# New orders of independent work on all engines, and six matmuls with unread results, in an attention and expert kernel

### Which function is being tuned?

```python
ln = layernorm(latents, ln_l_g, ln_l_b)        # latents = layernorm(x)
kv = concat([layernorm(ctx) @ Wkv.T, ln @ Wlkv.T], axis=1)
qn = rmsnorm(ln @ Wq.T, qn_g) * SCALE
kn = rmsnorm(k, kn_g)
attn = softmax(where(full_mask, einsum('bhid,bhjd->bhij', qn, kn), -max))
x = x + einsum('bhij,bhjd->bhid', attn, v) @ Wo.T + bo
# then, on xs = layernorm(x):
dist = sqrt(|xs - centroid|^2);  w, sel = top_k(dist, 2);  w = softmax(w)
out = sum over the 2 chosen e of w_e * ((silu(xs @ Wg[e] + bg[e]) * (xs @ W1[e] + b1[e])) @ W2[e] + b2[e])
x = x + out
```

### What was edited?

On GpSimd, VectorE, ScalarE and TensorE pieces of the body of a batch change places; no piece is added or left out there. On VectorE the third and fourth maximum move ahead of pieces for the next batches, the layer norm of batch `f` (`dve_xz`, `dve_cn`) moves from the first half of the body to the second, and `dve_centre` moves to the end. On GpSimd `pool_rms(p, n, 1)` and `pool_rstd3` come before `pool_rstd1`. Ahead of the bodies, TensorE gets six matmuls of 384 columns, whose results nobody reads, in three places of the preparation of batch 0. These are all the changes:

```diff
--- before.py
+++ after.py
@@ -501,14 +501,13 @@
             n, m, f = after(b, 1), after(b, -1), after(b, 2)
             if not last:
                 pool_rms(p, n, 0)
+                pool_rms(p, n, 1)
+            if not first:
+                pool_rstd3(p, m)
             if ahead:
                 pool_rstd1(p, f)
-            if not last:
-                pool_rms(p, n, 1)
-            if ahead:
                 pool_xb(p, f)
             if not first:
-                pool_rstd3(p, m)
                 pool_router(p, m)
                 pool_weights(p, m)
             if last:
@@ -768,37 +767,36 @@
             if not last:
                 dve_ss(v, n, 0)
             dve_split(v, b)
+            dve_max(v, b, 2)
             if not last:
                 dve_keys(v, n, 0)
-            if ahead:
-                dve_xz(v, f)
-            if not last:
                 dve_ss(v, n, 1)
-            dve_max(v, b, 2)
-            if ahead:
-                dve_cn(v, f)
             dve_den(v, b, 0)
             dve_o(v, b, 0)
             if not first:
                 dve_x2(v, m)
+            dve_max(v, b, 3)
             if not last:
                 dve_keys(v, n, 1)
-            dve_max(v, b, 3)
             if not first:
                 dve_xf(v, m)
             if not last:
                 dve_prep(v, n, 7)
-                dve_centre(v, n)
+            if ahead:
+                dve_xz(v, f)
+                dve_cn(v, f)
+            if not last:
+                dve_max(v, n, 0)
             if not first:
                 dve_top(v, m)
-            if not last:
-                dve_max(v, n, 0)
             dve_den(v, b, 1)
             dve_o(v, b, 1)
+            if ahead:
+                dve_prep(v, f, 1)
             if not first:
                 dve_place(v, m)
-            if ahead:
-                dve_prep(v, f, 1)
+            if not last:
+                dve_centre(v, n)
 
         @block.vector
         def _(v):
@@ -827,8 +825,8 @@
             dve_xz(v, 1)
             dve_cn(v, 1)
             dve_max(v, 0, 0)
+            dve_prep(v, 1, 1)
             dve_centre(v, 0)
-            dve_prep(v, 1, 1)
             dve_body(v, 0, first=True)
             with v.Fori(0, 2) as i:
                 dve_body(v, (i, 1, 2))
@@ -1053,8 +1051,8 @@
             act_mask(s, 1)
             s.wait_ge(gqk_done, 1)
             act_prep(s, 0, 6)
+            act_prep(s, 1, 0)
             act_exp(s, 0, 0)
-            act_prep(s, 1, 0)
             act_prep(s, 1, 2)
             act_body(s, 0, first=True)
             with s.Fori(0, 2) as i:
@@ -1221,19 +1219,27 @@
             pe_pv(t_, b, 2)
             if not last:
                 pe_prep(t_, n, 7)
+            pe_pT(t_, b, 3)
             if not first:
                 pe_post(t_, m, 2)
-            pe_pT(t_, b, 3)
+            if not last:
+                pe_scores(t_, n, 0)
             if not first:
                 pe_post(t_, m, 3)
-            if not last:
-                pe_scores(t_, n, 0)
             pe_pv(t_, b, 3)
+            if ahead:
+                pe_prep(t_, f, 0)
+                pe_prep(t_, f, 1)
             if not first:
                 pe_post(t_, m, 4)
             if ahead:
-                for step in range(4):
-                    pe_prep(t_, f, step)
+                pe_prep(t_, f, 2)
+                pe_prep(t_, f, 3)
+
+        def keep_busy(times):
+
+            for _ in range(times):
+                nc.tensor.matmul(Ta[:, 0:3 * D], eye[:], wqkv_l[:], start=True, stop=True)
 
         @block.tensor
         def _(t_):
@@ -1244,8 +1250,11 @@
             t_.wait_ge(setup_v, 1)
             nc.tensor.matmul(O_ps[:, 0:E], fold_c[:], cenT[:], start=True, stop=False)
             nc.tensor.matmul(O_ps[:, 0:E], fold_cc[:], cen2[:], start=False, stop=True).then_inc(router_pe, 1)
-            for step in range(6, 8):
-                pe_prep(t_, 0, step)
+            keep_busy(3)
+            pe_prep(t_, 0, 6)
+            keep_busy(2)
+            pe_prep(t_, 0, 7)
+            keep_busy(1)
             pe_scores(t_, 0, 0)
             t_.wait_ge(setup_v, 3)
             for step in range(4):
```

### What does the profiler show before the change?

How to read it: one execution, slowest core, us unless ns; L and a number is a source line. 1 busy time by engine, 2 the same in 40 slices (tenths; PEclk the granted TensorE clock), 3 DMA queues, 4 the chain that set the end, 5 groups by cost and what they waited for, 6 DMA issues and landing times. The chain is left out here.

```text
span 406.3 us, 6935 instructions
## 1 busy us (share of the span) xinstructions
PE 307.5 (76%) x1677; PEld 243.5 (60%) x1678; DVE 226.2 (56%) x740; ACT 159.2 (39%) x367; POOL 169.8 (42%) x233
## 2 busy tenths in 40 slices
PE   1569799798798798798798899323999898989500
PEld 0336477576576576576576677312898787878400
DVE  4454545774664664664655724461677676767313
ACT  1415436354354344344345442110445454545200
POOL 3851404437337437328328251561143333334313
PEclk9857779799599689689689956855899999999855
DMA  6800400304003103103003000001111121111054
GB/s 170 245 5 0 120 0 12 110 0 118 29 2 106 39 0 111 34 0 106 8 1 106 9 28 0 14 26 42 29 49 54 46 64 41 55 45 46 15 164 147
DMA packets 24026, 22.32 MB, mean 55 GB/s; under 512 B 7354, under 2 KB 20532, under 8 KB 24000
## 3 DMA queue, kind: packets, MB, share of 16 engines
q1 hardware_dynamic: 21344, 16.72, 14.5%
q0 software_dynamic: 2656, 5.30, 4.3%
HBM read 15.66 MB, written 6.80 MB: 55 GB/s over the span
## 5 line engine op out<-in xcount | busy, mean ns | idle before, releaser
L568 POOL DMA_INDIRECT results<-kvq x39 | 38.3, 983 | 74.1 <-DVE kvq L911 74.1
L969 ACT ACTIVATE prob<-sm,negmax 128x768 f32<-128x768 f32 x32 | 30.0, 936 | 99.8 <-DVE negmax L653 99.8
L1169 PEld LDWEIGHTS O_ps<-kvq,pT 128*128 128x128 f32 x384 | 55.0, 226 | 13.2 <-issue 12.8
L1169 PE MATMUL O_ps<-kvq,pT 128*128 128x64 f32 x384 | 59.8, 316 | 0.4 <-ACT pT L978 0.4
L653 DVE CUSTOM_DVE_ANT_0 sm<-S_ps,mbias,nrq 128x768 f32<-128x768 f32 x32 | 32.5, 1015 | 30.5 <-PE S_ps L1147 21.5
L1146 PE MATMUL S_ps<-kT,qT 64*128 64x512 f32 x64 | 44.0, 773 | 0.9 <-DVE kT L623 0.9
L1155 PE MATMUL Ta<-eye,prob 128*128 128x128 f32 x96 | 21.6, 348 | 24.7 <-ACT prob L969 24.7
L478 POOL DMA_INDIRECT sorted_rows<-rows_out,pos x32 | 32.2, 1007 | 14.4 <-issue 7.2
L1074 ACT ACTIVATE pT<-S_ps 128x342 f32<-128x342 f32 x39 | 17.8, 457 | 51.7 <-PE Ta L1280 36.5
L1299 PE MATMUL O_ps<-w_parts,hT_hi 115*128 x117 | 33.4, 354 | 4.0 <-DVE kvq L911 2.8
L1155 PEld LDWEIGHTS Ta<-eye,prob 128*128 128x128 f32 x96 | 15.3, 180 | 30.2 <-ACT prob L969 26.9
(11 more groups left out here) (183 smaller groups left out, 729.3 us busy)
## 6 DMA issues: line engine op xcount, KB each, us to landing
w_in<-in_w SPq DMA_DIRECT2D x8, 342.0 KB
w_last<-in_w_last SPq DMA_DIRECT2D x8, 342.0 KB
kvq<-sorted_rows SPq DMA_DIRECT2D x39, 65.0 KB, 1.8
cs<-in_ctx SPq DMA_DIRECT2D x8, 192.0 KB, 4.5
w_in<-in_w SPq DMA_DIRECT2D x8, 172.5 KB
kvq<-results SPq DMA_DIRECT2D x2, 640.0 KB, 5.0
sorted_rows<-pad_row POOLq DMA_DIRECT2D x8, 130.0 KB, 5.0
xs<-in_x SPq DMA_DIRECT2D x8, 128.0 KB, 3.6
```

What stands on the lines that cost most here:

```text
L568: nc.gpsimd.indirect_dma_start(out=results[:, :], out_offset=bass.IndirectOffsetOnAxis(ap=xt[q].bitcast(U32)[:, D + 1:ROW], axis=0), in_=y ...
L969: nc.scalar.activation(prob[q][:], sm[q][:], ACT.Exp, bias=negmax[:, q:q + 1], scale=-1.0, accum_out=den[:, u:u + 1]).then_inc(prob_ready, 1)
L1169: ins = nc.tensor.matmul(O_ps[:, u * DH:(u + 1) * DH], pT[q][:, j * P:(j + 1) * P], kvq[par(b)][:, j, D + h * DH:D + (h + 1) * DH], start= ...
```

### How fast was the old version?

| what | value |
|---|---|
| median of three runs | 411.44 us (410.81 to 412.7) |
| the profiled execution, its own time | 408.14 us |
| its span in the trace | 406.3 us |
| TensorE matmuls busy | 307.5 us (76%) |
| VectorE busy | 226.2 us (56%) |
| ScalarE busy | 159.2 us (39%) |
| GpSimd busy | 169.8 us (42%) |
| mean granted TensorE clock | 0.825 |

### What happened to the run time?

The edit saved 12.2% of the run time.

The changed kernel takes 360.66 us (median of four runs, 360.22 to 360.73) where the kernel before takes 411.12 us beside it. The ratio is 0.8778, with a 95% interval of 0.8726 to 0.883: about 50 us, or 12%, less. The span of the profiled execution went from 406.3 to 358.8 us, 47.5 us less (the profiled execution of before, 408.14 us, lies some 3 us under its median).

What follows compares the result with a forecast made beforehand. The prediction took the attention bodies to be bound by a chain through all engines, with TensorE standing still once in each. Its sum was 411.4 - 36 (bodies) - 2 (added matmuls), about 373 us, range 362 to 388.

Steps and rivals of the forecast that it cites:

- The wait of the third maximum: Attention bodies: moved behind the split of the weights, the third unit's maximum starts at about 128.1 us, some 4.4 us less.
- The half clock behind the wait: TensorE after the third unit's wait: value product 2.82 against 1.55 us, the rest in ratio; 2.5 to 3 us in all.
- The length of the new body: Body with layer norm: from 30.34 us to about 23 to 24; five times 6.5 us and once 4 make 36 us.
- The sum: Whole kernel: 411.4 - 36 for the bodies - 2 for the added matmuls, about 373 us.
- The late layer norm: VectorE, in the bodies: should be free, as its roots are ready by the time VectorE gets to it.
- the strongest way to a slower kernel: Late layer norm holds back the next batch's first maximum, over 8 us a body: about 420 us; slower given 0.04.
- The six matmuls: Preparation of batch 0: they fill waits such as 4.36 us; give 1 to 3 us, or cost about 1 us.

### Why the prediction had the wait right and the gain too small

**What happened.** The kernel went from 411.1 us to 360.7 us; 373 us was predicted, with a range down to 362 us. The main cause is the new order of VectorE's work, completed by that of TensorE and, by what is left over, that of GpSimd: the bodies with a layer norm ahead lost a stall and the half clock behind it, and a steady body fell from 30.5 to 22.3 us. These six bodies won 44.7 us of the span's 47.5 us. With VectorE's order alone the kernel took 373.6 us in two of its runs, against 409.0 us before on the same chip, over two thirds of the whole gain, and 382.3 us in the two others, still over half of it. ScalarE's order changed only in the preparation of batch 0, not in the bodies, and was not tried alone. The times between the starts of the four units' transposes show where it went, for one body of each trace:

| kernel | 1 to 2 | 2 to 3 | 3 to 4 | 4 to next 1 | body, us |
|---|---|---|---|---|---|
| before | 5.62 | 8.79 | 8.22 | 7.90 | 30.5 |
| third maximum alone moved (the longest of its bodies) | 5.62 | 4.58 | 7.71 | 11.19 | 29.1 |
| wait kept, filled with five matmuls | 5.63 | 8.80 | 4.64 | 7.19 | 26.3 |
| VectorE's order alone | 5.70 | 4.66 | 5.11 | 9.80 | 25.3 |
| VectorE's and TensorE's orders | 5.62 | 4.58 | 5.29 | 8.31 | 23.8 |
| all orders and six matmuls | 5.62 | 4.58 | 4.74 | 7.31 | 22.3 |

**The wait of the third maximum: right.** It was said that the maximum stands behind a layer norm that waits for GpSimd's roots, and that 4.4 us a body go. From the second unit to the third it is 4.2 us less, and the maximum starts 0.14 us after its scores.

**The half clock behind the wait: the step that failed, by its size.** It was put at 2.5 to 3 us a body, by carrying the ratio of one product (2.82 to 1.55 us) over to what follows. With the wait kept and only filled with five unread matmuls, the body went from 30.5 to 26.3 us, although the third unit came as late as before: 3.6 us in the stretch from the third unit to the fourth and 0.7 us behind it, over 4 us for the clock alone. The whole stretch from the third unit to the fourth runs at half clock (granted 0.50, TensorE busy all of the 8.2 us): transposes, scores and product in a chain, with keys and the router's transposes behind them. The trace of before had this number ready. Its body 6, which has no such layer norm ahead, does the same TensorE work between the same two units at full clock:

```profile
223.72 0.55 PE L1155 MATMUL Ta<-eye,prob 128*128 128x128 f32 x3 [1.48 <-ACT prob L969]
...
228.36 0.55 PE L1155 MATMUL Ta<-eye,prob 128*128 128x128 f32 x3
```

That is 4.64 us against 8.22 us, so 3.6 us for this stretch alone.

**The length of the new body: too long.** Wait and clock as they were put, 4.4 and 2.75 us, gave a body of 23.2 us. The prediction then said 23 to 24 us and counted only 6.5 us a body, a discount that no row carried. Measured is 22.3 us, with TensorE busy 29.1 of 30 us (140 to 170 us). The clock put too low and this discount together are 1.8 us in each of four bodies. Body 0 won 6.0 us where 4 were said, and body 1, whose wait was shorter, 5.4 us where 6.5 were said. In all the bodies brought 44.7 us, not 36 us (the terms as written, five times 6.5 and once 4, are 36.5). Outside them the start won 4.2 us and body 6 1.0 us, and the rest lost 2.4 us.

**The other orders: not foreseen.** The sum gave the whole gain of the bodies to one moved maximum and had no term for the rest, but the rest was needed. With the third maximum alone moved, the kernel took 383.1 us: the layer norm then held back the keys and the fourth maximum, and the clock fell behind the fourth unit instead (up to 7.7 us from the third unit to the fourth, and 11 to 12 us on to the next body in four of six bodies). With all of VectorE's order, TensorE still waited 1.3 us for the router's picks (its choice of experts), and the clock fell behind it; bodies averaged 25.4 us. TensorE's order, which puts transposes of the next batch but one into that wait, brought 23.6 us. What is left, to 22.3 us, came with GpSimd's order and the preparation's; the traces point to GpSimd's, but no run has it alone.

**The late layer norm: right.** It was said to be free in its new place, and the strongest way to a slower kernel was that it holds back the first maximum of the next batch. It ends at 135.96 us, that maximum's scores only at 136.05 us, and the maximum starts at 136.19 us: it holds back nothing.

**The six matmuls: right where they stand, open in the whole.** They were put at 1 to 3 us. Without them the preparation's last part, from the keys to the first transposed probabilities, takes 11.65 us, with them 9.01 us: 2.6 us, or 1.9 us counted from the start. The new orders in the preparation gave another 1.7 us that the sum left out. But the kernel without them took 356.9 us at a ratio of 0.874, and the changed kernel 360.7 us in one set of runs and 356.2 us in another (0.878 and 0.866). In the traced runs with them the clock falls at a 0.95 us wait ahead of the last body, and that costs more than they bring, about 6 us. That the fall comes from the matmuls was not shown: in the trace without them the same wait left the clock alone, but the kernel before has no added matmuls either, and its clock fell there as well, behind 0.86 us.

**The clock.** The rows show two levels, a granted clock of 1.00 (2.4 GHz) and of 0.50 (1.2 GHz). Behind the 4.07 us wait of the kernel before that ends at 165.11 us, the clock is at 0.50 with TensorE busy 9.89 of 10 us, and at full speed after that:

```profile
165.00:175.00 10.00, 9.89 (x37) 7.87 (x37) 5.43 (x16) 3.66 (x10) 2.30 (x5) 0.50 0.00 0
175.00:190.00 15.00, 14.29 (x84) 10.43 (x84) 9.13 (x39) 9.00 (x21) 9.07 (x11) 1.00 0.08 23
```

The Trainium skill, "TensorE: Matmul & The Clock Gate", Part 1, describes this as a gate: "the default state is throttled, and activity releases the throttle." These two rows agree, and so do the first four projections of each kernel, which took 2.90 us against 1.53 us later. How soon work releases it varied: ahead of body 7 the changed kernel stayed at 0.51 for 15 us in which TensorE was busy throughout. The same part calls the number of matmuls that run slow at the start of one and the same kernel run-variable. No run here counts those; what does vary from run to run here is the mean granted clock of the changed kernel, from 0.880 in its run of 363.5 us to 0.914 in that of 355.2 us.

### What carries over to other kernels?

When a row shows an engine coming back slow after a wait, size the loss from the whole stretch that it runs slow, set against a place in the same trace where the same work runs at full speed, not from one instruction's ratio. Look for in-order engines where urgent work stands behind work for a later batch, and check the order on every engine that feeds it: one piece moved gave 26 us here, all the orders together about 50 us. A wait too long to remove can be filled, but filling won less than removing it.

### What did the runs show of the hardware that was not expected?

- Behind a wait of about 1 us the clock fell in some executions and not in others: behind a wait of 0.95 us it fell to 0.51 for some 15 us in the changed kernel, and stayed at 1.00 in the kernel without the six matmuls. The length of a wait alone does not tell.
- The granted clock of the profile stood at 1.00 in the first 15 us of every trace, although the first four projections, at about 11 us, took 2.90 us, as at half clock, and 1.53 us at full. Durations of equal pieces are the better witness there.
- The clock can be slow to come back. With VectorE's and TensorE's new orders the mean granted clock from 20 to 55 us was 0.52, with TensorE busy 30.7 of 35 us:

```profile
20.00:55.00 35.00, 30.69 (x90) 20.52 (x91) 13.25 (x38) 11.64 (x25) 11.75 (x16) 0.52 0.13 37
```

- VectorE's product of two tensors in SBUF (the on-chip memory) for the keys took 1.21 us while GpSimd added its own two tensors, and 0.69 us in the changed kernel. In the same trace it took 0.69 us at 55.93 and 77.80 us, where GpSimd's addition did not run beside it, and 1.12 and 0.92 us at 124.51 and 172.09 us, where it did. One row of each:

```profile
100.01 0.72 POOL L443 TENSOR_TENSOR xb<-xs,bo_b 128x256 f32 x1
...
100.07 1.21 DVE L638 TENSOR_TENSOR kn<-kvq,rms 128x512 f32<-128x512 f32 x1
```

The Trainium skill, "GPSIMD Engine Reference", Specifications, says that GpSimd shares its SBUF interfaces with VectorE and contends with instructions that have two SBUF inputs. The trace agrees; no run took the overlap away by itself with all else the same.
